# Layer 3's scores with the keys on the partitions, masked as they are copied, and new lists for the order of steps

**Profile.** One profiled execution on the slowest core, in us unless ns is written; L12 is line 12 of the kernel. 1 busy time (PEld: TensorE's weight loads), 2 busy tenths in 40 slices (PEclk: granted clock), 3 DMA queues, 4 the chain that ended last, 5 costly groups with the idle time before them and its releaser, 6 DMA issues. The chain is left out here.

```text
span 4069.2 us, 64040 instructions
## 1 busy us (share of the span) xinstructions
PE 3181.4 (78%) x19444; PEld 2677.9 (66%) x19444; DVE 2575.3 (63%) x6995; ACT 1671.7 (41%) x3958; POOL 1010.2 (25%) x1324
## 2 busy tenths in 40 slices
PE   4878878874859999999588688859937878885991
PEld 2555545544848888888588577658836767675991
DVE  3777677764754666666454688758845666663882
ACT  2444444432632333333243233336635555553550
POOL 1333333330010222121100455510033333331006
PEclk7667676766976999999689788879966666665995
DMA  6040531003520000000122011135510000002552
GB/s 233 7 177 7 213 137 45 15 7 85 155 84 5 14 16 15 13 16 10 44 74 61 21 31 31 28 110 163 164 36 16 16 18 19 16 18 59 172 173 62
DMA packets 188033, 263.17 MB, mean 65 GB/s; under 512 B 63041, under 2 KB 140927, under 8 KB 187650
## 3 DMA queue, kind: packets, MB, share of 16 engines
q1 hardware_dynamic: 128866, 220.54, 16.9%
q0 software_dynamic: 58880, 39.22, 4.2%
HBM read 140.04 MB, written 118.77 MB: 64 GB/s over the span
## 5 line engine op out<-in xcount | busy, mean ns | idle before, releaser
L1140 PE MATMUL L0ps<-L0t_kv,c_bmask 111*111 111x444 f32 x440 | 301.3, 795 | 61.3 <-POOL L0t_kv L1087 60.7
L1087 POOL TENSOR_TENSOR L0t_kv<-L0t_P,L0t_small 111x444 f32<-111x444 f32 x220 | 213.3, 971 | 411.2 <-DVE L0t_small L839 409.3
L829 DVE TENSOR_TENSOR L0t_kv<-L0t_P,L0t_vb 111x444 f32<-111x444 f32 x198 | 151.1, 763 | 93.2 <-ACT L0t_vb L1025 92.2
L1020 ACT ACTIVATE L0t_vb<-L0ps 111x444 f32<-111x444 f32 x220 | 118.1, 537 | 212.1 <-PE L0ps L1140 211.0
L3031 ACT ACT_TABLE_LOAD x137 | 175.8, 1283 | 2.4
L1140 PEld LDWEIGHTS L0ps<-L0t_kv,c_bmask 111*111 111x111 f32 x440 | 97.1, 254 | 118.1 <-POOL L0t_kv L1087 81.7
L2201 POOL DMA_INDIRECT L3t_yk<-y_rows,L3t_ixg x96 | 132.5, 1381 | 43.6 <-issue 26.0
L303 PE MATMUL L2ps<-L2t_kx,L2t_qx 96*111 96x296 f32 x264 | 114.0, 609 | 25.4 <-DVE L2t_kx L284 25.4
L257 PE MATMUL L3ps<-c_ident,L3t_V 111*96 111x111 f32 x132 | 34.3, 354 | 123.2 <-DVE L3t_V L248 123.2
L2187 POOL DMA_INDIRECT x_rows<-L2t_xs,L2t_ixc x88 | 121.8, 1384 | 35.4 <-issue 35.4
L3227 POOL DMA_INDIRECT out_rows<-y_rows,sent_rows x44 | 61.3, 1394 | 273.5 <-PEq L3219 260.4
(11 more groups left out here) (764 smaller groups left out, 10639.5 us busy)
## 6 DMA issues: line engine op xcount, KB each, us to landing
x_rows<-zero SPq DMA_DIRECT2D x18, 1920.0 KB
y_rows<-zero SPq DMA_DIRECT2D x18, 1920.0 KB
l3b_raw<-in_l_w SPq DMA_DIRECT2D x52, 576.0 KB
l2b_raw<-in_l_w SPq DMA_DIRECT2D x52, 432.0 KB
l0b_raw<-in_l_w SPq DMA_DIRECT2D x36, 360.0 KB
l2b_rows_in<-x_rows SPq DMA_DIRECT2D x52, 192.0 KB
y_rows<-l2b_rows_out SPq DMA_DIRECT2D x52, 192.0 KB, 2.0
cap_raw<-in_l_w SPq DMA_DIRECT2D x16, 576.0 KB, 7.1
```

Of the source, the lines that this page charges most:

```text
L829: dve.tensor_tensor(B[c]["kv"][:, :, :], B[c]["P"][:, :, :], B[c]["vb"][:, :, :], ALU.mult).then_inc(done[c], 1)
L1020: act.activation(B[c]["vb"][:, :, :].rearrange("p h m -> p (h m)"), ps[c][0:T, 1, 0:H * NTOK], ACT.Ln).then_inc(done[c], 1)
L1087: pool.tensor_tensor(B[c]["kv"][:, :, :], B[c]["P"][:, :, :], over(B[c]["small"][:, 6, :].unsqueeze(2), [T, H, NTOK]), ALU.mult).then_inc( ...
L1140: pe.matmul(ps[c][0:T, 1, 0:H * NTOK], K["bmask"][:, :], B[c]["kv"][:, :, :].rearrange("p h m -> p (h m)"), start=True, stop=True).then_in ...
```

**Starting point.**

| | before |
|---|---|
| time, median of 3 | 4077.91 us |
| the profiled execution's own time | 4070.96 us |
| its span | 4069.2 us |
| busy, PE / DVE / ACT / POOL | 78% / 63% / 41% / 25% |
| mean granted TensorE clock | 0.776 |
| tokens of layer 0 / 1 / 2 / 3, us from the span's start, about | 29-948 / 1202-1991 / 2259-2659 / 2996-3745 |

**Computes.**

```
q_f = jax.nn.elu(q.astype(jnp.float32)) + 1.0
k_f = jax.nn.elu(k.astype(jnp.float32)) + 1.0
v_f = v.astype(jnp.float32)
...
kv_input = jnp.einsum('blhd,blhe->blhde', k_f, v_f) * gate[..., None, None]
kv_input = kv_input * dt[..., None, None]
z_input = k_f * dt[..., None]
log_decay = jnp.log(decay_rate)[..., None]
cum_log_decay = jnp.cumsum(jnp.broadcast_to(log_decay, (Bx, Lx, H, 1)), axis=1)
df = jnp.exp(cum_log_decay)
safe_df_z = df + 1e-08
kv_states = jnp.cumsum(kv_input / safe_df_z[..., None], axis=1) * df[..., None]
z_states = jnp.cumsum(z_input / safe_df_z, axis=1) * df
out_num = jnp.einsum('blhd,blhde->blhe', q_f, kv_states)
den = jnp.clip(jnp.sum(q_f * z_states, axis=-1, keepdims=True), 1e-05, None)
out = (out_num / den).reshape(Bx, Lx, D)
```

**Patch.** The keys are copied plainly to kT and each query is spread over its group's heads with zeros (qh), so that a product with kT on the stationary side gives scores with the keys on the partitions, 111 queries to a head. The mask "seen" (same image, key at or before query) is multiplied in as they are copied from PSUM straight to pT. PSUM holds eight heads at a time, so scores and copies come in two parts (S, Pm, S2, Pm2). The steps px, pt, pc0, pc1, pt2, pc2 are gone. ScalarE's record of its loaded table is cleared where the loop's body begins. Lists ORDER for all four layers are new, and so are the CUTS of layer 3.

```
-CUTS = {... 3: ('e_max', 'av', 'ff1')}
+CUTS = {... 3: ('r_add', 'Pm2', 'f3_cp')}
...
 ORDER = {  # the lists of layers 0, 1, 2 and 3 are all replaced; that of layer 3:
-        "y0 e_max y1 ff1 y2 q_tr ff_s kx y3 q_dg p_sig ff_m p_one n0_stats p_inv n0_aggr n0_log p_amp n0_rstd av p_ph p_abs "
-        "n0_norm p_cos r1_sq d_s p_mul gather p_tmp d_m r1_log p_sig2 d_r p_one2 d_f r1_rstd o r2_sq r1_norm p_inv2 ff2 r2_log "
-        "h4 p_lin p_clip f1_tr r2_rstd p_dec r2_norm fo_tr f1_cp h_st v_x fo_cp n4_stats n4_aggr S lat n4_log n4_rstd P_m proj "
-        "lat_act n4_norm og f4_tr px ao big f4_cp x2 h3 r3_sq gt g_cp ge_top pt r3_log r3_rstd ge_keys ge_repl r3_norm big_cp "
-        "ge_mask pc1 f3_tr qk_sq pos pc0 pt2 g_sub f3_cp qk_ss val g_exp pc2 qk_log qk_rs count d_top g_w g_sum eq ix qk_n "
-        "g_rc qk_w g_n r_cos wm r_sin r_add ws keep e_min e_exp ",
+        "f3_cp Pm2 ff1 av y0 ff_s y1 y2 r_add y3 n0_stats n0_aggr e_min ff_m n0_log n0_rstd n0_norm e_exp r1_sq e_max d_s "
+        "gather q_tr r1_log d_m r1_rstd d_r r1_norm f1_tr d_f o qh r2_sq ff2 r2_log k_cp f1_cp r2_rstd lat p_sig r2_norm fo_tr "
+        "p_one lat_act fo_cp p_inv p_amp h4 h_st p_ph p_abs p_cos proj p_mul n4_stats p_tmp n4_aggr big n4_log p_sig2 n4_rstd "
+        "p_one2 n4_norm p_inv2 f4_tr p_lin og f4_cp p_clip gt big_cp p_dec v_x ao g_cp x2 S ge_top h3 r3_sq ge_keys qk_sq "
+        "ge_repl r3_log ge_mask r3_rstd qk_ss Pm r3_norm pos g_sub qk_log val g_exp count d_top g_w f3_tr qk_rs g_sum qk_n S2 "
+        "qk_w eq r_cos ix g_rc g_n r_sin wm ws keep ",
...
-def staged(eng, turn, S, layer, done):
+def staged(eng, turn, S, layer, done, body_begins=lambda: None):
...
     with eng.Fori(0, loops) as i:
+        body_begins()
...
-              "q_tr q_dg|kx p_sig ... v_x S P_m " + SPREAD + "d_s d_m d_r d_f o " + ...
+              "q_tr k_cp|qh p_sig ... v_x S Pm S2 Pm2 av d_s d_m d_r d_f o " + ...
...
-                        yield from heads_expand(dve, go, done, B, ps, HG, K["hmask16"])
+                        yield "qh"
+                        for c in done:
+                            go(c, "qh")
+                            for o in range(2):
+                                ins = dve.tensor_tensor(B[c]["qh"][:, o, :, :],
+                                                        over(ps[c][0:CK, 0, o * T:(o + 1) * T].unsqueeze(1), [CK, HG, T]),
+                                                        over(K["hmask16"][:, 0:HG].unsqueeze(2), [CK, HG, T]), ALU.mult)
+                            ins.then_inc(done[c], 1)
...
-                        yield "P_m"
-                        for c in done:
-                            go(c, "P_m")
-                            dve.tensor_tensor(B[c]["P"][:, :, :],
-                                              ps[c][0:T, 0, 0:H * NTOK].rearrange("p (h m) -> p h m", m=NTOK),
-                                              over(K["causal01"][:, :].unsqueeze(1), [T, H, NTOK]), ALU.mult
-                                              ).then_inc(done[c], 1)
-                        yield from blocks_expand(dve, go, done, B, H, K["in_image"])
-                        yield from probs_copy(dve.tensor_copy, go, done, B, ps, "pc1", 1, 4)
+                        yield "Pm"
+                        for c in done:
+                            go(c, "Pm")
+                            for b in range(2):
+                                ins = dve.tensor_tensor(B[c]["pT"][0:T, 4 * b:4 * b + 4, :],
+                                                        ps[c][0:T, b, 0:4 * T].rearrange("p (h n) -> p h n", n=T),
+                                                        over(K["seen"][:, :].unsqueeze(1), [T, 4, T]), ALU.mult)
+                            ins.then_inc(done[c], 1)
+                        yield "Pm2"
+                        for c in done:
+                            go(c, "Pm2")
+                            dve.tensor_tensor(B[c]["pT"][0:T, 8:H, :],
+                                              ps[c][0:T, 0, 0:4 * T].rearrange("p (h n) -> p h n", n=T),
+                                              over(K["seen"][:, :].unsqueeze(1), [T, 4, T]), ALU.mult).then_inc(done[c], 1)
...
-                        yield from query_blocks(act, go, done, B, ps, "q_dg", 0)
+                        yield "k_cp"
+                        for c in done:
+                            go(c, "k_cp")
+                            act.copy(B[c]["kT"][:, :, :].rearrange("p o t -> p (o t)"), ps[c][0:CK, 1, 0:2 * T]
+                                     ).then_inc(done[c], 1)
...
-                        yield from probs_copy(act.copy, go, done, B, ps, "pc0", 0, 0)
-                        yield from probs_copy(act.copy, go, done, B, ps, "pc2", 0, 8)
...
-                staged(act, turn, S, 3, done)
+                staged(act, turn, S, 3, done, here.clear)
...
-                        yield from scores_tensor(pe, go, done, B, ps, HG)
-                        yield from values_stage(pe, go, done, B, ps, H, DV, [b["Vx"][:, :, :].rearrange("p h d -> p (h d)") for b in B], H, ident)
+                        def scores(c, b, h0, h1):
+                            o, h, n = h0 // HG, h0 % HG, h1 - h0
+                            at = h0 % 4 * T
+                            return pe.matmul(ps[c][0:T, b, at:at + n * T], B[c]["kT"][:, o, :],
+                                             B[c]["qh"][:, o, h:h + n, :].rearrange("p h n -> p (h n)"), start=True, stop=True)
+
+                        yield "S"
+                        for c in done:
+                            go(c, "S")
+                            scores(c, 0, 0, 4)
+                            scores(c, 1, 4, 6)
+                            scores(c, 1, 6, 8).then_inc(done[c], 1)
+                        yield "S2"
+                        for c in done:
+                            go(c, "S2")
+                            scores(c, 0, 8, H).then_inc(done[c], 1)
+                        yield from values_tensor(pe, go, done, B, ps, H, DV,
+                                                 [b["Vx"][:, :, :].rearrange("p h d -> p (h d)") for b in B], H)
```

More of the change, by code:

```diff
@@ L118 @@
 SIZE = 1
-CUTS = {0: ('k2', 'w7', 'pt'), 1: ('a.sm_scale', 'a.o_cp', 'sm_sub'), 2: ('S', 'm_sum', 'n1_aggr'), 3: ('e_max', 'av', 'ff1')}
+CUTS = {0: ('k2', 'w7', 'pt'), 1: ('a.sm_scale', 'a.o_cp', 'sm_sub'), 2: ('S', 'm_sum', 'n1_aggr'), 3: ('r_add', 'Pm2', 'f3_cp')}
 ORDER = {
     0:
[11 rows of a table removed]
-        "a.pc2 ge_top S ge_keys ge_repl ge_mask pos g_sub val sm_scale kp g_exp wk_cp count d_top a.av v g_w g_sum a.o eq ix "
-        "g_rc sm_max g_n a.S gather kw a.o_tr wm ws gi keep ",
-    2:
[L136 to L139, removed]
[5 rows of a table removed]
-        "ge_mask pc1 f3_tr qk_sq pos pc0 pt2 g_sub f3_cp qk_ss val g_exp pc2 qk_log qk_rs count d_top g_w g_sum eq ix qk_n "
-        "g_rc qk_w g_n r_cos wm r_sin r_add ws keep e_min e_exp ",
[11 rows of a table added]
+        "kx a.av q_dg f4_cp gt a.o g_cp gather ge_top ge_keys ge_repl S ge_mask a.o_tr pos g_sub sm_scale val kp g_exp count "
+        "d_top g_w g_sum eq ix g_rc g_n kw wm a.S ws v gi sm_max keep ",
+    2:
+        "y0 y1 n0_stats n0_aggr m_sum n1_aggr n0_log m_inv n0_rstd n1_log S n0_norm n1_rstd f0_tr pn n1_norm f0_cp pt h3 "
+        "sm_max qkT r1_sq h_st pc1 r1_log r1_rstd pc0 gather r1_norm sm_sub f1_tr xr f1_cp kx av gt g_cp ge_top v ge_keys "
+        "ge_repl ge_mask oc1 oc0 q_dg pos sm_exp g_sub sm_sum val g_exp proj count d_top vb g_w g_sum eq ix g_rc sm_inv g_n wm "
+        "mix_f ws mix_a h1 keep mix_b n1_stats ",
+    3:
+        "f3_cp Pm2 ff1 av y0 ff_s y1 y2 r_add y3 n0_stats n0_aggr e_min ff_m n0_log n0_rstd n0_norm e_exp r1_sq e_max d_s "
[4 more added lines that the diff above has]
+        "qk_w eq r_cos ix g_rc g_n r_sin wm ws keep ",
@@ L2762, in layer3_tokens @@
               "lat lat_act big big_cp qk_sq qk_ss qk_log qk_rs qk_n qk_w r_cos|r_sin r_add e_min e_exp e_max "
-              "q_tr q_dg|kx p_sig p_one p_inv p_amp p_ph p_abs p_cos p_mul p_tmp p_sig2 p_one2 p_inv2 p_lin p_clip p_dec v_x "
-              "S P_m " + SPREAD + "d_s d_m d_r d_f o " + rms_steps("r2") + turn_steps("fo") +
+              "q_tr k_cp|qh p_sig p_one p_inv p_amp p_ph p_abs p_cos p_mul p_tmp p_sig2 p_one2 p_inv2 p_lin p_clip p_dec v_x "
+              "S Pm S2 Pm2 av d_s d_m d_r d_f o " + rms_steps("r2") + turn_steps("fo") +
               "proj og ao x2 h3 " + rms_steps("r3") + turn_steps("f3") + "ff1 ff_s ff_m ff2 h4 h_st " +
@@ L2773, in layer3_tokens @@
     with ExitStack() as ctx:
-        shapes = attention_shapes(H, D)
+        shapes = dict(pT=[128, H, T], kT=[CK, 2, T], qh=[CK, 2, HG, T], V=[T, C])
         shapes.update(ROUTER_SHAPES)
@@ L2779, in layer3_tokens @@
         B, ps = tile_buffers(ctx, nc, sb, 3, shapes)
-        share(B, H)
         for c, b in enumerate(B):
@@ L2785, in layer3_tokens @@
             b["ff"] = b["pT"][:, 0:HID, :]
+            b["oT"] = b["kT"]
```

(12 more changed lines are left out.)

**Outcome.** Faster: a run takes 3.7% less time than it did.

The kernel after takes 3918.14 us (median of 4 runs, 3898.72 to 3927.64) against 4067.81 us for the kernel before (4 runs, 4041.84 to 4081.64). The ratio is 0.9633, with a 95% interval of 0.9565 to 0.9701: 3.7% faster, 150 us. The profiled execution took 3927.64 us.

What follows compares the result with a forecast made beforehand. Layer 3's tokens were taken as bound by the chain of small steps of four tiles in flight together with TensorE's fixed order; 45 us there plus 8 us from layers 0 to 2 gave 4078 - 53 = 4025 us, range 3970 to 4085.

Steps and rivals of the forecast that it cites:

- The new lists of layers 0 to 2 move the same work about; I give them 8 us: Token phases of layers 0 to 2: new order lists only rearrange the same work, saving 8 us.
- the size of layer 3: Layer 3's tokens: 1.8 us saved a tile, times 25 (22 tiles and three of filling), 45 us.
- the better of two cases: Layer 3, per tile: 0.7 us saved where latency alone binds, 1.9 us where TensorE's order binds; 1.8 us taken.
- where TensorE's order binds it is 1.9 us: Layer 3: if TensorE's fixed order of work sets the period, dropping twelve transposes saves 1.9 us a tile.
- the price: Layer 3: the twelve transposes cost 24.8 us over 13 tiles, 1.9 us of TensorE a tile.
- the new lists should also close some of the 4.0 us of waits: Layer 3: TensorE waits 4.0 us a tile for normed rows; the new lists should remove part of it.
- the 2.9 us by which a tile's own chain was to get shorter: Layer 3: a tile's chain loses spreads, transposes and their copies, less two masked copies: about 2.9 us.
- The counter-case: Lists of layers 0 to 2 1.5% worse and layer 3 giving only 18 us, or its clock below 0.63; 4090 us.

**Why the prediction was right or wrong.**

The direction was right: faster by over 1% had a chance of 0.52. The size was wrong: 53 us forecast, 150 us measured, and the time, 3918 us, lies below the range's lower end of 3970 us.

**The main cause of the outcome is the new order of steps; the work that was taken off TensorE counted only together with it.** With the new lists of layers 0 to 2 alone, nothing of layer 3 changed, the kernel took 3986 us where it took 4063 us: 77 us, half of the saving. The other half, 68 us on top of that, comes from layer 3, and needs its new scores and its new list together: new scores in the old list took 3983 us, old scores in the new list 3982 us, both together 3918 us. Counted the other way round, layer 3's change alone saved 96 us (3967 us) and the three lists 49 us on top, so the halves are rough.

**The step that failed first: "The new lists of layers 0 to 2 move the same work about; I give them 8 us".** They gave 77 us. The page before had the room: in layers 0 and 1 alone TensorE stood idle for 205 of 919 us and 69 of 789 us. The same instructions in another order left it idle for 186 and 41 us. In layer 0 they also ran at a higher granted clock (the share of full speed that TensorE is given), 0.73 in place of 0.68, and were busy for 34 us less. Layer 2 became 35 us longer, its clock falling from 0.83 to 0.72.

**The second step that failed is the size of layer 3: 1.8 us for each of its 22 tiles and three more of filling, 45 us in all. It was 3.5 us a tile (30.8 to 27.3) and 80 us (720.7 to 640.9).** Two things were missing. First, the prediction took the better of two cases, "where TensorE's order binds it is 1.9 us", as if it held with any list. In the old list it does not: a tile takes 30.7 us with the old or the new scores, and with its feed-forward products done in 3.8 or in 7.0 us, since TensorE, when it is sooner done, waits 2.4 to 5.3 us for VectorE's query and key rows. There the new scores took the same work away and the busy time rose from 554 to 577 us, the clock falling from 0.64 to 0.56. Second, the price was read from a kernel in which half the tiles ran at the higher clock. In the kernel after, and with the old scores in the new list, the feed-forward products stay at half clock in every tile; the old scores' transposes cost 2.7 us a tile there and not 1.9, and 1.3 us of waits for the spread and a copy go with them. With the new scores a tile takes 27.3 us in that list, with the old ones 30.6 us.

**Twelve unused transposes a tile, put back on TensorE in the kernel after, left the time at 3918.6 us and the stretch at 641.5 us. That is a balance by luck, and does not show that TensorE's work is free.** Their work is there (2.3 us a tile, 32.6 us over 14 tiles). In the tiles in which the clock stayed low a tile grew from 27.3 to 29.3 us, the price that the prediction had. In 13 of 22 tiles the feed-forward products behind them ran at about full clock, 3.7 to 4.6 us in place of 7.0 us, and those tiles take 25.8 us. The mean clock rose from 0.61 to 0.68, and the two kinds of tile cancel.

**The step that was right: "the new lists should also close some of the 4.0 us of waits".** The wait for normed rows went from 4.0 to 1.1 us a tile, and TensorE's idle time in layer 3 from 161 to 105 us, 56 us of the 80. It is the list that closes it: with the old list in place the wait stayed at 4.1 us a tile in spite of the new scores, and with the new list and the old scores it was 1.0 us.

**The terms were taken as a sum of parts.** The prediction charged each part by itself, at a fixed duration of an instruction. A stretch here is TensorE's idle time plus its work divided by the clock, and the clock moves with the order. The new list alone cut idle time by 42 us and busy time rose by 35 us for the same instructions; the new scores alone cut 26 us of idle time and busy time rose by 23 us. Together they cut 58 us of idle time and 18 us of busy time at a clock of 0.61. A smaller slip changes nothing: the 2.9 us by which a tile's own chain was to get shorter are 3.5 us when the spreads, the transposes and all three copies are added from the rows, less two masked copies.

**The counter-case was half right.** It named lists that are worse on the chip and a clock that falls as TensorE has less to do. Both exist: layer 2's new list takes 433 to 442 us in six kernels where the old one took 400 and 401 us, and layer 3's clock fell to 0.56 with the new scores in the old list. Neither outweighed the rest of the change.

Layer 2 shows the clock at its plainest. The middle of its tokens, before and then after, the same steps in the two orders (length, TensorE busy, weight loads, VectorE, ScalarE and GpSimd busy, the clock, DMA):

```profile
2300.00:2620.00 320.00, 284.63 (x2047) 227.71 (x2045) 257.94 (x814) 114.31 (x380) 179.46 (x238) 0.87 0.13 30
```

```profile
2204.00:2540.00 336.00, 317.75 (x1939) 258.75 (x1938) 247.42 (x771) 110.02 (x357) 184.28 (x233) 0.73 0.12 28
```

TensorE is busy for 89% of the stretch before (284.63 of 320) and 95% after (317.75 of 336), and 1939 records now take longer than 2047 did, at a clock of 0.73 in place of 0.87. The new order closed waits, and the longer busy time at the lower clock was more than that.

The Trainium skill says in "TensorE: Matmul & The Clock Gate", section "What's actually happening", that the clock has two rates and that a monitor chooses between them by how busy TensorE has been of late. The two levels are what the rows show: 0.50 in a tile's feed-forward products, 1.00 in the experts' phase from 2850 to 2950 us before. By that rule a busier engine would keep the higher clock; the rows of layer 2 go the other way, and here the measurement decides. The same page says in its part on the PE-mode transpose that transposes do not bring on the full rate. In the kernel after with twelve of them a tile added they ran at 0.50 in one tile that was read (3214.5 to 3216.7 us), but the mean clock of layer 3 rose from 0.61 to 0.68, and right behind them 13 tiles of 22 went at or near full clock, where none did without them, so the trace of these transposes in fp32 does not agree.

What stays open: what about the added transposes brings the clock up, and why in 13 tiles and not in the other 9. Nor was it tried which of the old scores' steps, the spread or the copies, keeps the clock low in the new list: the idle time there was nearly that of the new scores with transposes added (121 and 118 us), and the busy time 65 us longer. The new list of layer 3 always came with its new stage bounds, so the two are not told apart.

**What to carry to other kernels.**

In a kernel of many small steps on engines that work in a fixed order, an order list is a change as large as any other: charge it by the idle time of the busiest engine in each stretch, not by the work moved. Before charging work that is taken off TensorE, compare the tiles in which its products run at full clock with those at half clock: where both take the same time (30.7 and 30.9 us here), something else sets the period and the work is worth little; where they differ (25.8 and 29.3 us), it is worth its duration at the clock that is granted there. Two changes that gave 3 and 4 us alone gave 68 us together, so judge a new way of computing only with an order made for it. And when a run comes out even, look at the single tiles before calling the work free.

**What the runs showed of the hardware.**

- Adding work to TensorE can shorten its busy time: 264 transposes more, and layer 3's busy time fell from 536 to 524 us, with the clock at 0.68 in place of 0.61.
- A stretch with no idle time is not one at full clock: in the kernel after, 32 feed-forward records and 24 with the values took 7.01 and 4.53 us back to back, at 0.50, and the 32 took 7.0 us or more in all 22 tiles. With twelve transposes put ahead of them without a wait they took 3.7 to 4.6 us in 13 tiles of 22 and 7.0 us in 9.
- A higher clock need not shorten anything: in the kernel before, feed-forward products at full clock were done 3.2 us sooner, and TensorE then waited 2.4 to 5.3 us for VectorE; a tile took 30.7 us, and 30.9 us at half clock.
- The same instructions in two orders ran at mean clocks of 0.87 and 0.73 (layer 2), the lower one with the engine busy for the larger share.
